# Two-layer attention block on eight cores: layer 0's q and k projection as three float32r products from the third image on

## The edit

From the third image on (b of 2 and more), the projection is computed as three float32r products of high and low parts: `wqk_hi` and `wqk_lo` are made once (ScalarE and VectorE); for each half of an image ScalarE copies `x_raw` into `x_hi` and GpSimd subtracts to get `x_lo`. There is one buffer of each, in parts of `in_hi` and `in_lo` that layer 0 does not use otherwise. The second half's projection moves from one step after the first to three steps after it, its high and low parts are taken in one step, and the copy of k is a step later. The next image's x is now loaded once GpSimd has read the buffer, in steps 0 and 3 of the image in place of 1 and 2. The gram's four pairs of tiles go from steps 4, 5, 6, 7 to 5, 6, 7, 7. To make room, `ut` shares the memory of `gram_w`.

```diff
-QK = {(b, h): qk_step(b) + h for b in range(1, B) for h in range(2)}
+QK = {(b, h): qk_step(b) + (h if b == 1 else 3 * h) for b in range(1, B) for h in range(2)}
 QK_TAKEN = {key: step + 1 for key, step in QK.items()}
-QK_LO_TAKEN = {key: step + (1 if key == (1, 1) else 2) for key, step in QK.items()}
-K_DOUBLED = {b: qk_step(b) + (2 if b == 1 else 3) for b in range(1, B)}
-
-X_LOAD = {(b, h): (5, 6)[h] if b == 2 else NT * (b - 2) + 1 + h for b in range(2, B) for h in range(2)}
+QK_LO_TAKEN = {(b, h): step + (2 if h == 0 else 1) for (b, h), step in QK.items()}
+K_DOUBLED = {b: qk_step(b) + (2 if b == 1 else 4) for b in range(1, B)}
+X_SPLIT = {(b, h): NT * (b - 1) + (-2, 1)[h] for b in range(2, B) for h in range(2)}
+X_LO_TAKEN = {(b, h): NT * (b - 1) + (-1, 1)[h] for b in range(2, B) for h in range(2)}
+
+X_LOAD = {(b, h): (5, 6)[h] if b == 2 else NT * (b - 2) + 3 * h for b in range(2, B) for h in range(2)}
...
-GRAM = {(b, i): NT * (b + 1) + 4 + i for b in range(OWN) for i in range(NT // 2)}
+GRAM = {(b, i): NT * (b + 1) + (5, 6, 7, 7)[i] for b in range(OWN) for i in range(NT // 2)}
...
-        ut = sb("ut", [P, 2, C])
...
+        wqk_hi = sb("wqk_hi", [P, KC, P], F32R)
+        wqk_lo = sb("wqk_lo", [P, KC, P], F32R)
...
+        ut = gram_w
...
+        x_hi, x_lo = (a[:, 1, :].rearrange("p (k n) -> p k n", k=KC) for a in (in_hi, in_lo))
...
-                sp.wait_ge(qk_proj, 2 * (b - 1) + h + 1)
+                if b <= 2:
+                    sp.wait_ge(qk_proj, 2 * (b - 1) + h + 1)
+                else:
+                    sp.wait_ge(x_lo_pool, 2 * (b - 3) + h + 1)
...
+                if b >= 2:
+                    pe.wait_ge(wqk_lo_done, 1)
+                    pe.wait_ge(x_lo_pool, 2 * (b - 2) + h + 1)
                 for k in range(KC):
                     if b == 0:
                         pe.wait_ge(x0_loaded[k][h], 16)
-                    last = mm(m_ps[:, h, :], wqk_raw[:, k, :], x_raw[:, h, k, :],
-                              k == 0, k == KC - 1)
+                    if b < 2:
+                        last = mm(m_ps[:, h, :], wqk_raw[:, k, :], x_raw[:, h, k, :],
+                                  k == 0, k == KC - 1)
+                    else:
+                        last = mm3(m_ps[:, h, :], wqk_hi[:, k, :], wqk_lo[:, k, :],
+                                   x_hi[:, k, :], x_lo[:, k, :], k == 0, k == KC - 1)
...
+            def split_x(b, h):
+                act.wait_ge(x_loaded[h], 16 * b)
+                if b > 2 or h > 0:
+                    act.wait_ge(qk_proj, 2 * b + h)
+                copy(x_hi[:, :, :], x_raw[:, h, :, :]).then_inc(x_hi_done, 1)
...
+            copy(wqk_hi[:, :, :], wqk_raw[:, :, :]).then_inc(wqk_hi_done, 1)
...
                 for b, h in at_step(QK_TAKEN, g):
                     take_k(b, h)
                     take_q(b, h)
+                for b, h in at_step(X_SPLIT, g):
+                    split_x(b, h)
...
+                if g == W0_FOLD + 3:
+                    dve.wait_ge(wqk_hi_done, 1)
+                    less_hi(wqk_lo[:, :, :], wqk_raw[:, :, :], wqk_hi[:, :, :]).then_inc(wqk_lo_done, 1)
...
                     take_lo(0, g - H_LAG)
+                for b, h in at_step(X_LO_TAKEN, g):
+                    pool.wait_ge(x_hi_done, 2 * (b - 2) + h + 1)
+                    nc.gpsimd.tensor_tensor(x_lo[:, :, :], x_raw[:, h, :, :],
+                                            x_hi[:, :, :].bitcast(F32), ALU.subtract)\
+                        .then_inc(x_lo_pool, 1)
```

More of the change, by code:

```diff
@@ L203, in attention_blocks @@
                              "q_hi_done", "q_lo_done"))
+        wqk_hi_done, wqk_lo_done, x_hi_done, x_lo_pool = (
+            sem(s) for s in ("wqk_hi_done", "wqk_lo_done", "x_hi_done", "x_lo_pool"))
         mean_set, shift_ps, shift_ready, tok_shifted, v_hi_done, v_lo_done = (
```

## The program it belongs to

```python
v = jnp.einsum('oc,bcn->bno', Wv, xf)
q = jnp.einsum('ic,bcn->bni', Wq, xf)          # 64 rows
k = jnp.einsum('ic,bcn->bin', Wk, xf)          # 64 rows
relation = jnp.einsum('bni,bim->bnm', q, k) / dist
relation = jax.nn.softmax(relation, axis=-1)
y = jnp.einsum('bnm,bmo->bno', relation, v)
...
u = jnp.einsum('oc,bchw->bohw', Wu, y)
mean = jnp.mean(u, axis=(0, 2, 3), keepdims=True)   # over all 8 images
...
return jax.nn.relu(u_bn + x)
```

## Where the time went without the edit

| | us |
|---|---|
| median of the runs | 420.43 |
| lowest of the runs | 419.15 |
| the profiled execution's own time | 420.72 |
| its span in the profile (slowest core) | 418.9 |
| TensorE busy | 399.6 (95%) |
| VectorE busy | 329.0 (79%) |
| ScalarE busy | 270.9 (65%) |
| GpSimd busy | 247.9 (59%) |

### One profiled run, no edit

One profiled execution on the slowest core, in us unless ns is written; L12 is line 12 of the kernel. 1 busy time (PEld: TensorE's weight loads), 2 busy tenths in 40 slices (PEclk: granted clock), 3 DMA queues, 4 the chain that ended last, 5 costly groups with the idle time before them and its releaser, 6 DMA issues.

```text
span 418.9 us, 7375 instructions; the slowest of 8 cores (413.2 to 418.9 us)
## 1 busy us (share of the span) xinstructions
PE 399.6 (95%) x2662; PEld 358.0 (85%) x2662; DVE 329.0 (79%) x527; ACT 270.9 (65%) x454; POOL 247.9 (59%) x145
## 2 busy tenths in 40 slices
PE   8689899999999999999999999999999997999995
PEld 8348788988997998899889979999999987888984
DVE  0498999988997999799889879999881367578853
ACT  1756887877677768767777876697674334345541
POOL 0366799895877779776957778698565001013321
PEclk9869999999999999999999999999999998999997
DMA  5868778756855885687569555846752000044452
GB/s 125 248 179 235 202 187 267 201 132 190 221 151 112 245 227 120 156 234 197 119 186 252 123 125 144 228 104 150 215 122 67 2 0 2 0 100 102 102 134 67
DMA packets 50771, 62.55 MB, mean 149 GB/s; under 512 B 5616, under 2 KB 45680, under 8 KB 50288
## 3 DMA queue, kind: packets, MB, share of 16 engines
q1 hardware_dynamic: 50448, 61.57, 57.3%
q10 hardware_dynamic: 288, 0.52, 0.7%
HBM read 19.60 MB, written 1.05 MB: 49 GB/s over the span
## 4 chain that ended last, share of the span: by engine, by line
PE 74%; DVE 12%; DMA 6%; issue 3%; ACT 3%; SPq 2%; POOL 0%; DVEq 0%; ACTq 0%
PE a_ps L358 41%; PE m_ps L358 16%; PE s_ps L358 16%; DVE turned L844 5%; DMA pt<-turned 3%; DMA x_raw<-x_dram 3%; DVE pexp L831 2%; SPq L305 2%; ACT pexp L773 1%; DVE neg_max L1026 1%; PE s_ps L490 1%; DVE pt_lo L854 1%; ACT pt_hi L656 1%; DVE kt L818 1%; DVE qs L818 1%
## 5 line engine op out<-in xcount | busy, mean ns | idle before, releaser
L1082 POOL TENSOR_TENSOR pt_lo<-pt,pt_hi 128x1024 fp32r<-128x1024 f32 (+2 forms) x51 | 115.4, 2263 | 96.3 <-ACT pt_hi L656 96.2
L844 DVE STREAM_TRANSPOSE turned<-pexp 128x1024 f32<-128x1024 f32 x72 | 149.3, 2074 | 4.4 <-ACT pexp L773 4.4
L358 PE MATMUL a_ps<-v,pt_hi 128*128 128x256 f32 x752 | 137.5, 283 | 0.7 <-DVE pt_lo L854 0.6
L358 PEld LDWEIGHTS a_ps<-v,pt_hi 128*128 128x128 f32 x752 | 118.2, 190 | 4.5 <-DVE pt_lo L854 1.5
L358 PE MATMUL a_ps<-v,pt_lo 128*128 128x256 f32 x376 | 106.2, 282 | 0.0
L697 ACT ACTIVATE pexp<-pexp,neg_max 128x1024 f32<-128x1024 f32 x64 | 73.6, 1150 | 41.2 <-DVE neg_max L836 40.9
L831 DVE CUSTOM_DVE_ANT_0 pexp<-s_ps,fixed 128x1024 f32<-128x1024 f32 x64 | 77.9, 1217 | 22.3 <-PE s_ps L358 16.8
L358 PE MATMUL s_ps<-kt,qs 128*128 128x512 f32 x256 | 78.2, 428 | 4.6 <-DVE row_max L831 3.6
L656 ACT ACTIVATE pt_hi<-pt 128x1024 fp32r<-128x1024 f32 (+4 forms) x59 | 54.4, 935 | 30.6 <-DMA pt<-turned 30.6
L358 PEld LDWEIGHTS a_ps<-v,pt_lo 128*128 128x128 f32 x376 | 71.7, 191 | 0.0
L1082 POOL TENSOR_TENSOR in_lo<-pt,in_hi 128x1024 fp32r<-128x1024 f32 x21 | 50.5, 2407 | 21.9 <-ACT in_hi L656 21.7
(11 more groups left out here) (125 smaller groups left out, 473.2 us busy)
## 6 DMA issues: line engine op xcount, KB each, us to landing
pt<-turned SPq DMA_DIRECT2D x288, 128.0 KB, 2.7
tok<-x_tok_dram SPq DMA_DIRECT2D x15, 512.0 KB, 6.1
x_raw<-x_dram SPq DMA_DIRECT2D x14, 512.0 KB, 4.6
kt<-kt SPq DMA_DIRECT2D x7, 512.0 KB, 4.8
tok<-qkv_w_dram SPq DMA_DIRECT2D x1, 768.0 KB, 5.3
out_dram<-u SPq DMA_DIRECT2D x3, 256.0 KB, 3.2
fixed<-consts_dram SPq DMA_DIRECT2D x1, 576.0 KB, 11.4
x_raw<-x_dram ACTq DMA_DIRECT2D x2, 256.0 KB, 6.3
```

The source lines that it names most:

```text
L358: return nc.tensor.matmul(o, a, b, start=start, stop=stop)
L844: nc.vector.transpose(turned_32[:, slot, :, :, :].rearrange("p q a c -> p a q c"), pexp[:, n % 2, :].rearrange("p (a r q) -> p a q r", a=N ...
L1082: nc.gpsimd.tensor_tensor(by_quadrants(pt_lo, layer, n, part), by_chunks(layer, n, part), by_quadrants(pt_hi, layer, n, part).bitcast(F32) ...
```

## Timing with the edit

The kernel now needs 2.3% more time.

The changed kernel took 428.95 and 431.39 us in two runs, where the kernel before took 419.15 to 421.54 us: the ratio is 1.0233 with a 95% interval of [1.0136, 1.0331], so the change made the kernel slower by 1.4 to 3.3%. The forecast was 416.1 us (413.3 to 420.8).

A forecast was written before the change was run, and what follows sets the result against it. TensorE was taken to set the pace where the change acts. From 420.4 us, 5.8 us of projection time was subtracted and 1.5 us of stalls added, giving 416.1 us, range 413.3 to 420.8.

The forecast's parts named there:

- 5.8 us less TensorE time: Layer 0 projections from the third image on: up to 0.48 us saved for each of twelve halves, 5.8 us.
- 1.5 us of stalls: Layer 0: an allowance of 1.5 us for stalls, added to the forecast time.
- TensorE bounds the steady part: Where the change acts, TensorE is busy 36.81 of 37 us, so work taken from it shortens the span if others keep up.
- the projection saves 0.48 us for each half: TensorE, each projection half: 1.88 us as float32 against about 1.40 us for six float32r matmuls, saving up to 0.48 us.
- ScalarE and GpSimd have room: Steady part: added work takes GpSimd from 28.21 to about 33.0 of 37 us, ScalarE to about 29.9, both below TensorE.
- the slack: GpSimd lags 1.8 us at worst, fitting the 3.2 us between a tile's low part and its values, unless VectorE and ScalarE are late.
- The strongest way to be slower: GpSimd's lag adds to VectorE's; twelve low parts each hold the values up 1.1 us: 427.8 us; slower by over 2%: 0.04.
- VectorE's second extraction of q and k waits about 1 us for ScalarE each image: VectorE, step 4: second extraction waits for ScalarE in the same step, about 1 us per image, within its slack of 4 us.

The follow-up runs named there:

- the best kernel here: Changed kernel with four edits: third image's load earlier, second halves loaded in step 6, GpSimd order swapped, weights' low part in step 2; 415.81 and 416.43 us.

## Review

### Why the prediction was wrong

The prediction said 416.1 us, from 5.8 us less TensorE time and 1.5 us of stalls; measured were 428.95 and 431.39 us.

**Main cause.** GpSimd works in program order, and the change puts x's low part, which TensorE needs for the very next step's projection, behind the low part of a tile, which TensorE needs only after that projection. With those two GpSimd instructions swapped and nothing else, the kernel took 419.30 to 421.23 us, about 10 us less, and 0.9991 of the kernel before [0.9963, 1.0019]. In the changed kernel TensorE waited 3.5 to 7.1 us by core for x's low part at the third image (5.4 in the mean), and 1.3 to 6.5 us in all at later ones (3.8 in the mean); with the swap 1.3 to 3.5 us and at most 0.6 us. A lower clock follows: on one core, after 4.27 us without a matmul, the granted clock was 0.50, the 1.2 GHz level, from 56 to 59 us, and a pair of matmuls that takes 0.40 us at full clock took 0.63. With the swap the clock on that core fell to 0.50 as well, after a wait of 1.78 us, so this part is not what the swap gave back.

The swap does not undo everything. The first image, which ends before that wait, took 32.5 us before, 36.6 in the changed kernel and 36.4 with the swap (means of the cores). With only the load a step earlier it took 34.4, so about half of this part is the late load; the other half was not taken apart. The kernel with the swap comes out level because its third to seventh images are shorter than before, by 5.8 us in all.

**Two things made the order hurt.** Without either, the wait in the same places shrinks or goes.
- The third image's x was loaded in step 5 and used by TensorE in step 8; now ScalarE copies it in step 6, and stood still for 1.5 to 4.5 us, with everything queued behind it. Loaded a step earlier, the kernel took 427.83 us (median), and TensorE still waited 2.5 us on most cores.
- Half of x (512 KB), half of the tokens (512 KB) and the copy of k (512 KB) now go out in steps 3 and 4 of an image. The copy of k took 7.1 to 8.0 us to land in place of 4.7 to 4.9 (medians by core), and ScalarE waited up to 5.7 us for a moved tile, in place of 3.1. With x's second half loaded in step 6 the copy landed in 4.5 to 5.3 us, no core waited for x's low part after the third image's start, and the kernel took 424.17 us.

**Step by step.**
- That TensorE bounds the steady part was right: with the transfers spread it is full again, and the third to seventh images take 37.0 us each.
- That the projection saves 0.48 us for each half was too much. The 1.88 us of the old one was read as the length of a merged row, from first start to last end, which reaches past the start of the next matmuls; the new one was costed from start to start. Like with like, projection and scores went from 2.65 to 2.30 us, so 0.35 us for each half and 4.2 us for twelve, not 5.8.
- That ScalarE and GpSimd have room was right as a sum: GpSimd did 33.87 us of work in 37, where about 33.0 was forecast. It says nothing on when a result is ready.
- The step that failed is the slack. The prediction took the 3.2 us between the end of a tile's low part and its use as slack for everything on GpSimd. That was a tile with no projection ahead of its values, and x's low part has another use: the projection itself, which comes before the scores and before the values of the tile that it stands behind. In the kernel before, this projection started 0.9 to 3.0 us after that tile's low part was ready at the fourth to eighth images (2.1 in the mean of all cores), and at the third image 0.6 to 1.3 us before it was ready, on every core. x's low part takes 2.4 us more. So nothing was left at the later images and some 3 us were missing at the third; the longest waits in the changed kernel, 3.5 to 7.1 us, stood there. The tile was needed 2.65 us after the projection's start, so it could give way, as the swap showed.
- The new places of loads and of the copy of k were passed over as if they cost nothing. With the float32 projection kept they do cost nothing: that kernel took 416.56 to 418.56 us, 1 to 2 us less than before (418.71 and 419.53 us beside it). The forecast did not name this gain, nor the coupling to x's low part that turned it into a loss.
- The strongest way to be slower was GpSimd's lag, at 1.1 us for each half and 427.8 us. The engine was right, and its time came near the measured 428.95 us by luck; the form was not: the waits are few, the largest stands at the third image, and what waits is the projection and not the values.
- That VectorE's second extraction of q and k waits about 1 us for ScalarE each image was right later on (4.4 us over five images on most cores), and 2.1 to 2.4 us at the third image. It was not tried by itself. But of the 2.4 us by which the second image is longer in the best kernel here (38.5 against 36.1 us before), 1.6 are there with the float32 projection in the new steps too (37.7 us), where that wait was 0.7 us: they come with the new steps. The cause of the rest is open.

With the load earlier, the transfers spread, the order swapped and the weights' low part taken while GpSimd is idle, the kernel took 415.81 and 416.43 us. This is the number of the forecast, but not by its sum: by the rows about 4.2 us come from the projection, by the runs 1 to 2 us from the new schedule, and the start gives some back. That it comes out at the forecast is luck, as two sizes were off in opposite directions and the waits had to be removed first.

### What to carry to other kernels

When work is added to an in-order engine with spare time, ask for each new result when it is used, and when what it stands behind is used: order the queue by the time of use, not by the place in the code. A sum of busy times only shows that the work fits. If an instruction gets its input from a transfer some steps earlier than its old reader did, move the transfer as well. To compare the cost of two groups of matmuls, take both from start to the next group's start.

### What the runs showed of the hardware

VectorE's subtraction that makes the low part of the projection's weights (128x256, both inputs in SBUF) took 0.40 to 2.49 us by core. It takes 0.39 to 0.43 us on all eight cores in the kernel that runs it in step 2, where no GpSimd instruction overlaps it. The longest, in the changed kernel on core 7, VectorE and then GpSimd:

```profile
43.31 2.49 DVE L844 TENSOR_TENSOR wqk_lo<-wqk_raw,wqk_hi 128x256 fp32r<-128x256 f32 x1
```

```profile
43.17 2.35 POOL L1111 TENSOR_TENSOR pt_lo<-pt,pt_hi 128x1024 fp32r<-128x1024 f32 x1 [3.61 <-ACT pt_hi L673]
45.48 1.47 POOL L1096 TENSOR_TENSOR tok<-tok,shift 128x512 f32<-128x512 f32 x1
```

It started 0.14 us after GpSimd's instruction and ended 0.28 us after that one did: it seems to have stood still for the whole of it. On core 0 the two started the other way round, VectorE at 45.44 for 0.41 us and GpSimd at 45.45:

```profile
45.45 2.63 POOL L1111 TENSOR_TENSOR pt_lo<-pt,pt_hi 128x1024 fp32r<-128x1024 f32 x1 [3.34 <-ACT pt_hi L673]
```

There GpSimd's instruction took 2.63 us in place of about 2.40, and VectorE's was short. The Trainium skill, page "SBUF — State Buffer", section "Who interferes with whom", says that a VectorE instruction with two SBUF inputs contends with a GpSimd instruction that reads SBUF, and that the order of issue decides which one is blocked. The two cores agree with it: 2.49 us for VectorE when it started second, and 0.23 us more for GpSimd when that did. The effect on the kernel's time was not measured by itself.
